# Narrower one-hot rows (80 columns in place of 128) in the degree stage of a graph network kernel

**Profiler page.** One profiled execution on the slowest core, in us unless ns is written; L12 is line 12 of the kernel. 1 busy time (PEld: TensorE's weight loads), 2 busy tenths in 40 slices (PEclk: granted clock), 3 DMA queues, 4 the chain that ended last, 5 costly groups with the idle time before them and its releaser, 6 DMA issues.

```text
span 2957.9 us, 34335 instructions
## 1 busy us (share of the span) xinstructions
PE 2479.9 (84%) x12264; PEld 1708.9 (58%) x12264; DVE 1222.8 (41%) x3097; ACT 772.1 (26%) x1820; POOL 882.1 (30%) x919
## 2 busy tenths in 40 slices
PE   4668877766666766589979998999999998999999
PEld 3456555554555555467745565565555556566665
DVE  8777756746654655442572313141000004121221
ACT  0444533513432423032331104320000011413222
POOL 1277777775777777220030000120000000000000
PEclk9989999987887887779989999999999999989999
DMA  3234344343434344110022220032111000000001
GB/s 106 70 101 135 105 139 139 104 137 112 130 116 141 105 141 141 43 51 1 27 68 79 80 69 29 32 100 66 55 50 50 29 1 22 1 11 11 11 11 44
DMA packets 77702, 211.91 MB, mean 72 GB/s; under 512 B 16493, under 2 KB 33893, under 8 KB 76121
## 3 DMA queue, kind: packets, MB, share of 16 engines
q0 software_dynamic: 40800, 111.47, 12.8%
q1 hardware_dynamic: 36729, 98.17, 10.1%
HBM read 169.10 MB, written 40.47 MB: 71 GB/s over the span
## 4 chain that ended last, share of the span: by engine, by line
PE 66%; DMA 10%; DVE 10%; issue 6%; POOL 5%; ACT 2%; DVEq 1%; ACTq 0%; POOLq 0%
PE ps L1126 16%; PE ps L1162 13%; DMA rows<-table,src_i 10%; PE ps L561 8%; PE ps L1098 7%; POOL rows L500 5%; PE ps L1220 5%; PE ps L991 3%; PE ps L1002 3%; PE ps L890 1%; DVE onehot L680 1%; PE ps L1182 1%; PE ps L827 1%; PE ps L854 1%; DVE NN L1706 1%
## 5 line engine op out<-in xcount | busy, mean ns | idle before, releaser
L500 POOL DMA_INDIRECT rows<-table,src_i x832 | 804.5, 967 | 382.4 <-issue 293.9
L561 PE MATMUL ps<-onehot,rows 128*128 128x128 f32 x3328 | 551.8, 307 | 245.1 <-DMA rows<-table,src_i 204.8
L561 PEld LDWEIGHTS ps<-onehot,rows 128*128 128x128 f32 x3328 | 511.1, 217 | 372.9 <-issue 252.3
L1126 PE MATMUL ps<-AS,WA 128*128 128x400 f32 (+1 forms) x768 | 259.8, 501 | 11.6 <-ACT NN L1387 5.2
L1273 ACT ACTIVATE NN<-WB,AS 128x128 bf16<-128x128 f16 x416 | 163.6, 393 | 345.5 <-PE ps L890 344.6
L680 DVE TENSOR_SCALAR onehot<-iota_w,rel,wgt 128x128 f32<-128x128 f32 x848 | 230.2, 365 | 2.8 <-DVE iota_w L720 1.6
L890 PE MATMUL ps<-NN 128*128 128x500 bf16 x416 | 167.2, 402 | 70.1 <-DVE NN L1706 47.4
L1126 PEld LDWEIGHTS ps<-AS,WA 128*128 128x128 f32 x768 | 148.6, 194 | 121.6 <-ACT NN L1387 5.8
L1387 ACT ACTIVATE AS<-ps,small 128x400 f32<-128x400 f32 (+1 forms) x224 | 131.4, 587 | 334.3 <-PE ps L1126 334.3
L1126 PE MATMUL ps<-NN,WA 128*128 128x400 f32 (+1 forms) x640 | 213.4, 494 | 1.0 <-ACT rows L1400 0.7
L2121 DVE SCALAR_TENSOR_TENSOR X<-ps,WA,X 128x256 f32<-128x256 f32 x150 | 72.6, 484 | 272.0 <-PE ps L1220 272.0
(11 more groups left out here) (355 smaller groups left out, 3105.6 us busy)
## 6 DMA issues: line engine op xcount, KB each, us to landing
adjacency<-NN SPq DMA_DIRECT2D x8, 2550.0 KB, 9.2
onehot<-adjacency SPq DMA_DIRECT2D x40, 510.0 KB, 3.5
WA<-adjacency SPq DMA_DIRECT2D x40, 510.0 KB, 3.5
rows<-table,src_i POOLq DMA_INDIRECT x832, 2.7
table<-NN SPq DMA_DIRECT2D x10, 640.0 KB, 3.3
table<-WA SPq DMA_DIRECT2D x25, 256.0 KB, 2.0
WA<-in_experts SPq DMA_DIRECT2D x6, 768.0 KB, 5.0
table<-AS SPq DMA_DIRECT2D x5, 640.0 KB, 6.0
```

The lines of the kernel that those rows point to most:

```text
L500: nc.gpsimd.indirect_dma_start(slot_of(h, j, k), None, table[h - 1][:, :], bass.IndirectOffsetOnAxis(index, 0)).then_inc(gathered[h - 1][( ...
L561: mm = nc.tensor.matmul(EDGE[j % 2][:, c * P:(c + 1) * P], row[:, c * P:(c + 1) * P], onehot[:, j % 2 * U + k, :], start=(k == 0 and c == ...
L1126: mm = nc.tensor.matmul(o[:, 0:n.stop - n.start], weights[:, k, c * P:(c + 1) * P], src[:, k, n], start=(k == 0), stop=(k == chunks - 1))
```

**Starting point.**

- time, median of 3: 2962.41 us
- profiled execution, span: 2957.9 us
- TensorE matmul busy over the span: 2479.9 us (84%)
- VectorE busy over the span: 1222.8 us (41%)
- VectorE busy, 18 to 75 us / 75 to 90 us: 54.61 of 57 us / 15.00 of 15 us
- TensorE busy, 18 to 75 us: 32.52 of 57 us
- degree rounds: from 21.87 us (first one-hots) to 104.46 us (last sum)
- scaling of the rows that need the degrees begins: 109.63 us
- ScalarE normalises `X`, 25 instructions: from 92.06 us, for 12.40 us

**Computes.**

```python
def _gcn_norm(edge_index, edge_weight, num_nodes):
    ...
    deg = jax.ops.segment_sum(w, dst, num_segments=num_nodes)
    dinv = jnp.where(deg > 0, jax.lax.rsqrt(jnp.maximum(deg, 1e-12)), 0.0)
    norm = dinv[src] * w * dinv[dst]
    return (src, dst, norm)

# reference(...)
edge_index = jnp.stack([src, dst])
xn = _layernorm(x, axis=-1)
x = x + _L0_gnn_ref(xn, ...) + _L0_mix_ref(xn[None], ...)[0]     # 2 hops of gather, weight, segment sum
x = x + _L0_ffn_ref(_layernorm(x, axis=-1)[None], ...)[0]        # 8 experts
xn = _layernorm(x, axis=-1)
x = x + _L1_gnn_ref(xn, edge_index, ...) + _L1_mix_ref(xn[None], ...)[0]
x = x + _L1_ffn_ref(_layernorm(x, axis=-1)[None], ...)[0]        # 6 experts, top 2
```

**Change tried.** The one-hot instruction, the matmul and the addition of the degree stage cover 80 columns of each buffer, whose layout stays at 128. The stage counts its own passes in four small VectorE instructions after round 1, and VectorE and TensorE read that number after their 52 rounds in place of reading the old one ahead of them. Windows of a further pass move on by 80. The hops keep their 128 columns and their own count.

```diff
+DEGW = 80
+DEG_PASSES = -(-NODES // DEGW)
...
+        degree_passes_i = sb("degree_passes_i", [1, 1], I32)
...
-            pe.wait_ge(ranges_ready, 2)
-            windows = pe.value_load(passes_i[0:1, 0:1], min_val=1, max_val=T)
...
-                    mm = nc.tensor.matmul(EDGE[j][:, 0:P], wflat[:, bass.ds((row * U + k) * PARTS, P)],
-                                          onehot16[:, j, k, :], start=(k == 0), stop=(k == U - 1))
+                    mm = nc.tensor.matmul(EDGE[j][:, 0:DEGW], wflat[:, bass.ds((row * U + k) * PARTS, P)],
+                                          onehot16[:, j, k, 0:DEGW], start=(k == 0), stop=(k == U - 1))
...
+            pe.wait_ge(ranges_ready, 3)
+            windows = pe.value_load(degree_passes_i[0:1, 0:1], min_val=1, max_val=DEG_PASSES)
...
-            windows = dve.value_load(passes_i[0:1, 0:1], min_val=1, max_val=T)
             def one_hots(chunk, buffer):
                 nc.vector.tensor_tensor(
-                    onehot16[:, buffer, :, :], iota16.unsqueeze(1).to_broadcast([P, U, P]),
-                    rel16[:, bass.ds(chunk, U)].unsqueeze(2).to_broadcast([P, U, P]), ALU.is_equal).then_inc(onehot_ready[0], 1)
+                    onehot16[:, buffer, :, 0:DEGW], iota16[:, 0:DEGW].unsqueeze(1).to_broadcast([P, U, DEGW]),
+                    rel16[:, bass.ds(chunk, U)].unsqueeze(2).to_broadcast([P, U, DEGW]), ALU.is_equal).then_inc(onehot_ready[0], 1)
...
-                win = VB[0:PARTS, bass.ds(b, P)]
-                nc.vector.tensor_tensor(win, win, EDGE[j][0:PARTS, 0:P], ALU.add).then_inc(added[0], 1)
+                win = VB[0:PARTS, bass.ds(b, DEGW)]
+                nc.vector.tensor_tensor(win, win, EDGE[j][0:PARTS, 0:DEGW], ALU.add).then_inc(added[0], 1)
+
+            def count_passes():
+
+                st.do(nc.vector.tensor_scalar(sc[0:1, 96:96 + DEG_PASSES - 1], iota_w[0:1, 1:DEG_PASSES], float(DEGW), None, ALU.mult))
+                st.do(nc.vector.tensor_scalar(sc[0:1, 176:176 + DEG_PASSES - 1], sc[0:1, 96:96 + DEG_PASSES - 1], sc[0:1, 83:84], None, ALU.is_le))
+                st.do(nc.vector.tensor_reduce(sc[0:1, 85:86], sc[0:1, 176:176 + DEG_PASSES - 1], AX, ALU.add))
+                nc.vector.tensor_scalar(degree_passes_i[:, :], sc[0:1, 85:86], 1.0, None, ALU.add).then_inc(ranges_ready, 1)
+                dve.wait_ge(ranges_ready, 3)
...
             for r in range(ROUNDS):
                 one_round(r, r, r % 2)
+                if r == 1:
+                    count_passes()
                 beside(r)
+            windows = dve.value_load(degree_passes_i[0:1, 0:1], min_val=1, max_val=DEG_PASSES)
             next_window(0)
```

More of the change, by code:

```diff
@@ L531, in gather_general @@
             pool.wait_ge(piece_used, PIECES * (h - 2))
-            pool.wait_ge(ranges_ready, 3)
+            pool.wait_ge(ranges_ready, 4)
             general = pool.value_load(general_i[0:1, 0:1], min_val=1, max_val=T + 1)
@@ L577, in product_pass @@
             if general:
-                pe.wait_ge(ranges_ready, 3)
+                pe.wait_ge(ranges_ready, 4)
                 many = pe.value_load(general_i[0:1, 0:1], min_val=1, max_val=T + 1)
@@ L648, in next_window @@
                 dve.wait_ge(onehot_ready[0], w * (ROUNDS + 1) + ROUNDS + 1)
-                nc.vector.tensor_scalar(iota_w[:, :], iota_w[:, :], float(P), None, ALU.add).then_inc(pass_ready[0], 1)
+                nc.vector.tensor_scalar(iota_w[:, :], iota_w[:, :], float(DEGW), None, ALU.add).then_inc(pass_ready[0], 1)
                 dve.wait_ge(pass_ready[0], w * 3 + 2)
-                nc.vector.tensor_scalar(base_i[:, :], base_i[:, :], P, NP, ALU.add, ALU.min).then_inc(pass_ready[0], 1)
+                nc.vector.tensor_scalar(base_i[:, :], base_i[:, :], DEGW, NP, ALU.add, ALU.min).then_inc(pass_ready[0], 1)
                 dve.wait_ge(pass_ready[0], w * 3 + 3)
@@ L1688, in choose_path @@
                 nc.vector.tensor_scalar(general_i[:, :], scratch[0:1, 2702:2703], 1.0, None, ALU.add).then_inc(ranges_ready, 1)
-                dve.wait_ge(ranges_ready, 3)
+                dve.wait_ge(ranges_ready, 4)
             def cells_of(s):
```

**Predicted.** VectorE was taken to pace the degree stage, with TensorE close to bounding its rounds. Rounds save 18 us, less 0.7 us counting and 0.3 to 0.5 us reading: net 17 us, 2962.4 to 2945 us, 8 in 10 between 2940 and 2953.

**After the run.** The kernel now needs 0.74% less time.

The changed kernel takes 2941.29 us (median of 4 runs, 2937.46 to 2943.57), the kernel before 2961.99 us beside it (median of 4): 20.7 us less, ratio 0.9926 with a 95% interval of 0.9914 to 0.9939. One of those four executions took 3333.05 us, a slow one that the ratio leaves out; against the median of the other three, 2961.58 us, the gain is 20.3 us. The profiled execution has a span of 2939.2 us against 2957.9 us. The forecast was 2945 us, between 2940 and 2953.

The account below looks back on a forecast made before the run.

Parts of the forecast that it names:

- VectorE sets the pace, and the one-hot goes by its columns: Degree stage: VectorE paces the rounds; the one-hot, cut from 1024 to 640 columns, drops by 0.40 us to 0.80.
- the plain rounds: Degree stage, 18 rounds without statistics or aggregates: held by TensorE near 1.1 us, saving 0.28 us each, 5.0 us.
- The addition is mostly fixed and gives at most 0.03 us: VectorE's addition in each round of the degree stage: mostly fixed cost, so narrowing it gives at most 0.03 us.
- The end of the stage releases all that follows: End of the degree stage: releases transposes, inverse roots, row scaling and first-hop gathers, so its saving shifts everything behind it.
- ScalarE's normalisation: ScalarE, beside the degree stage: ends 5 us before the scaling begins, about 3 us of gain falls behind its start, stays hidden.
- The products of TensorE, narrowed, give at most 0.15 us a round: TensorE's 8 products of a round, 1.01 us before the change: narrower ones take off at most 0.15 us.
- the floor that was put under the rounds: From a one-hot's end to its addition: 0.14 + 1.01 + 0.23, less at most 0.15, about 1.25 us at the earliest.
- Rounds with statistics: Degree stage, 25 rounds: land at 1.27 us and save 0.39 us each, 9.8 us.
- those with aggregates: Degree stage, 9 rounds with aggregates: save about 0.35 us each, 3.2 us.
- The 18 us forecast for the rounds: Degree stage rounds together: 9.8 us with statistics, 3.2 us with aggregates and 5.0 us plain save 18 us.
- The bookkeeping costs 0.7 us for the count and 0.3 to 0.5 us for the late read: Degree stage: four counting instructions with waits cost 0.7 us, the read of the count at the end 0.3 to 0.5 us.
- A second pass, the way to a slower kernel: Some round's 1024 edges span over 80 nodes: 52 more rounds at about 1.3 us add 68 us, 3013 us; called unlikely.

**Why the forecast was right, and which term was mis-sized.**

**Main cause.** The one-hot instruction of VectorE, 53 of them, went from 1198 to 798 ns. The degree stage, from the first one-hot to the last addition, went from 82.59 to 61.78 us. With all widths at 128 and only the count of passes and its late reads changed it takes 83.07 us. From there, with the one-hot alone at 80 columns it takes 68.93 us, 14.1 us less (the kernel 2946.55 against 2960.91 us); with the products and additions alone at 80 it takes 79.96 us, 3.1 us less (the kernel 2957.32 us); with all three 21.3 us less. So 14.1 us come from the one-hot, 3.1 us from the rest, some 2 us of it the additions, and 4.1 us only when both are narrow, since a shorter product counts only once the one-hot no longer covers it.

**VectorE sets the pace, and the one-hot goes by its columns: right, but for the plain rounds.** The forecast said 0.40 us less; 400 ns were measured, 400/384 = 1.04 ns a column, and 999 ns with all widths at 104 (832 columns) lies on the same line. Before the change VectorE set the pace in the 34 rounds with statistics or aggregates, and after it still in the 25 with statistics. In the 18 plain ones the chain through the product was already the longer one before: it took 2.77 us for two rounds, where VectorE alone would take 2 x 1.34 = 2.68 us. The page Vector Engine (DVE) Microarchitecture Reference of the Trainium skill, under the rate slope and fixed cost, gives 1.0417 ns for a column and about 75 ns for an instruction, counted after the overlap with the next one. The trace agrees on the slope. What is left here is 798 - 640 x 1.0417 = 131 ns, of which 70 ns overlap with the addition that follows where VectorE does not wait, so 61 ns when the overlap is taken off, the figure that holds for this instruction.

**The addition is mostly fixed and gives at most 0.03 us: mis-sized.** It gave 0.047 us (270 to 223 ns for 48 columns), 0.98 ns a column, close to the one-hot's rate.

**The end of the stage releases all that follows: right.** The transposes behind it start 21.2 us earlier, and so does the first product of the first hop. ScalarE's normalisation stayed hidden, as forecast: it ended at 85.98 us, 2.5 us before the scaling began.

**The products of TensorE, narrowed, give at most 0.15 us a round: this term was mis-sized.** They went from 1.01 to 0.69 us, 0.32 us less. The kernel before showed the price, since its 128-column matmuls start 0.107 us apart, 0.83 ns a column; 0.15 us for 384 columns less is 0.39 ns a column. So the floor that was put under the rounds, 1.25 us from a one-hot's end to its addition, was too high: it is 0.14 + 0.69 + 0.21 = 1.04 us. Rounds with statistics save 0.44 us (1.664 to 1.226), not 0.39, and are still paced by VectorE; those with aggregates save 0.42, not 0.35. Plain rounds were forecast at 1.1 us, held by TensorE, and the last ones take 1.00: the chain through both engines holds them, as forecast, but shorter. That chain over two rounds is product 0.69, to the addition 0.21, to the one-hot 0.15, one-hot 0.81, to the next product 0.14, together 2.00 us, and before the change 1.01 + 0.21 + 0.20 + 1.21 + 0.14 = 2.77 us (2.78 measured). As long as this chain is the longer one, a shortening of either engine's instruction thus brings half of itself per round. With the products left at 128 and the one-hot at 80 the rounds took 1.36 us with statistics, which is 0.14 + 1.01 + 0.21, and 1.18 us at the end: that shows what the floor costs when it is real. The 18 us forecast for the rounds were 21.3 us (83.07 to 61.78 us).

**The bookkeeping costs 0.7 us for the count and 0.3 to 0.5 us for the late read: right in its parts, but one part was missing.** The count took 0.83 us in the kernel with all widths at 128, and the end 0.5 us (the stage grew by 0.48 us in all, from 82.59 to 83.07 us), but the old read ahead of the rounds was also gone, and the first one-hot starts 0.90 us earlier; the forecast had nothing for that. With all widths back at 128 the kernel takes 2961.4 against 2960.91 us, ratio 1.0001 (0.9992 to 1.0011): nothing.

**The sum.** The forecast was 17 us net, and 21.2 us were there when the first hop began: 3.3 us more in the rounds, 0.9 us at their start, and 0.1 us less of bookkeeping (1.0 in place of 1.1 us). Both misses go the same way, so they did not cancel, and the time of 2941.29 us lies close to the lower end of the range, 2940 us; one execution of four, 2937.46 us, lies below it. The range was wide enough for them by 1.3 us.

**A second pass, the way to a slower kernel, did not come.** The one-hot instruction ran 53 times after as before; each round's nodes fit in 80 columns.

**What to carry to other kernels.**

In a loop where two engines hand work to each other, write down both cycles: the sum of the instructions of the busiest engine, and the chain from one engine through the other and back over as many rounds as there are buffers. A narrower tile pays on whichever is longer; once they are close, shortening both together brought 4.1 us here that neither alone did. The rule was tried here on one loop with two buffers only. A width that was chosen for the largest case can be cut to what the data of a round needs, if a counted extra pass keeps the rest right, and such a count can cost nothing that shows when it takes over a read that stood ahead of the loop (ratio 1.0001, 0.9992 to 1.0011, with the count and the reads alone).

**What the runs showed of the hardware that was not expected.**

The products of this stage ran at TensorE's lower clock, though the rows give a granted clock of 1.00. After the first two of a round, successive matmuls start 0.107 us apart at 128 columns, 0.087 at 104 and 0.067 at 80: columns divided by 1.2 GHz. That is why 48 columns less gave 0.32 us over 8 matmuls and not half of it. With the one-hot alone at 80 columns TensorE was busy more of the time, 8.12 us of the stretch from 70 to 80 us against 6.36 us in the kernel before, and near 88 us its products fell from 1.01 to 0.61 us with starts 0.055 us apart, near the 0.053 us of 2.4 GHz. That the busier engine brought the step about is not shown; it is one execution. Its timeline, and windows of it and, last, of the kernel before (PE, PEld, VectorE, ScalarE, GpSimd busy, then the granted clock):

```profile
86.05 1.86 PE L610 MATMUL ps<-onehot,AS 128*128 128x128 bf16 x16 [0.38 <-DVE onehot L628]
...
88.42 0.61 PE L610 MATMUL ps<-onehot,AS 128*128 128x128 bf16 x8 [0.51 <-DVE onehot L628]
89.36 0.61 PE L610 MATMUL ps<-onehot,AS 128*128 128x128 bf16 x8 [0.32 <-DVE onehot L628]
```

```profile
70.00:80.00 10.00, 8.12 (x68) 6.22 (x66) 8.88 (x32) 0.23 (x1) 0.00 (x0) 1.00 0.00 0
80.00:87.00 7.00, 5.67 (x47) 4.32 (x45) 6.10 (x13) 6.55 (x14) 0.00 (x0) 1.00 0.01 4
88.00:90.30 2.30, 1.22 (x16) 0.93 (x16) 2.27 (x6) 2.30 (x5) 0.00 (x0) 1.00 0.00 0
```

```profile
70.00:80.00 10.00, 6.36 (x53) 4.94 (x52) 9.94 (x28) 0.00 (x0) 0.00 (x0) 1.00 0.01 2
```

The granted clock reads 1.00 on both sides of a step that halves the spacing, so in this first stretch of the trace it cannot be used to tell the level; the spacing of the matmuls can. TensorE: Matmul & The Clock Gate, a page of the Trainium skill, gives 106.7 ns from start to start at 128 columns for a cold array and 55.6 ns for a warm one (section on 56 against 53.3 ns); the trace agrees with both, 107 and 55 ns.

The clock also differs between executions in code that no edit touched: the same 106 matmuls far behind the edit took 20.0 us at a granted clock of 0.91 in the kernel with all widths at 104, and 22.8 us at 0.77 in the kernel before. And with the bookkeeping alone changed, the first hop's first product came 0.07 us later than before and the second hop's last product 3.4 us later (1219.4 against 1216.0 us), while the times of the two kernels agree. So a difference of some 3 us between two single executions says little about an edit here; the length of the edited stage does.
